# Loading x in two transfers, one for each sequence, with a semaphore for each

**Profiler page.** One profiled execution on the slowest core, in us unless ns is written; L12 is line 12 of the kernel. 1 busy time (PEld: TensorE's weight loads), 2 busy tenths in 40 slices (PEclk: granted clock), 3 DMA queues, 4 the chain that ended last, 5 costly groups with the idle time before them and its releaser, 6 DMA issues.

```text
span 134.7 us, 2591 instructions; the slowest of 8 cores (134.0 to 134.7 us)
## 1 busy us (share of the span) xinstructions
PE 119.8 (89%) x837; PEld 84.5 (63%) x837; DVE 106.4 (79%) x250; ACT 70.9 (53%) x152; POOL 68.4 (51%) x103
## 2 busy tenths in 40 slices
PE   6989999899999999979999999996879856998670
PEld 2357656675556656645698889994558533886550
DVE  1598999966853634388798898979999999999992
ACT  3257389866246585431195885765427342465320
POOL 7491069999500022022248501889948997072640
PEclk9999999999999999999999999999999999999996
DMA  3999980000000000000000048000570000000001
GB/s 102 211 262 304 298 320 17 9 3 0 5 0 0 15 0 0 5 0 0 0 2 5 0 107 200 7 5 0 128 186 0 0 0 0 0 0 5 0 25 56
DMA packets 4415, 7.67 MB, mean 57 GB/s; under 512 B 497, under 2 KB 3122, under 8 KB 4402
## 3 DMA queue, kind: packets, MB, share of 16 engines
q1 hardware_dynamic: 4256, 7.37, 20.1%
q10 hardware_dynamic: 146, 0.13, 0.4%
HBM read 5.07 MB, written 0.26 MB: 40 GB/s over the span
## 4 chain that ended last, share of the span: by engine, by line
PE 47%; DVE 24%; issue 17%; POOL 6%; DMA 4%; ACT 0%; SPq 0%; POOLq 0%
DVE h_hi L1075 13%; PE psum L510 6%; PE psum L592 4%; PE psum L611 4%; PE psum L568 4%; PE psum L741 4%; DMA par<-params 4%; PE psum L511 4%; PE psum L512 4%; PE psum L585 3%; PE psum L562 3%; PE psum L520 2%; PE psum L718 2%; DVE h_lo L1077 1%; PE psum L715 1%
## 5 line engine op out<-in xcount | busy, mean ns | idle before, releaser
L877 ACT ACTIVATE h_f<-psum,par 128x256 f32<-128x256 f32 (+1 forms) x48 | 25.9, 549 | 22.6 <-PE psum L512 22.6
L1077 DVE TENSOR_TENSOR h_lo<-h_f,h_hi 128x256 fp32r<-128x256 f32 (+1 forms) x48 | 31.8, 668 | 1.4
L1075 DVE CAST h_hi<-h_f 128x256 fp32r<-128x256 f32 (+1 forms) x42 | 22.3, 532 | 0.0
L718 PE MATMUL psum<-h_lo,w_hi 128*128 128x256 f32 (+1 forms) x48 | 16.8, 350 | 5.0 <-DVE h_lo L1077 5.0
L741 PE MATMUL psum<-idle_bf 128*128 128x512 bf16 x61 | 19.8, 429 | 1.2 <-DVE idle_bf L909 1.2
L426 POOL TENSOR_TENSOR rstd<-var_eps,minus_half 128x2 f32<-128x2 f32 x8 | 5.7, 712 | 28.8 <-DVE var_eps L926 28.7
L496 POOL TENSOR_TENSOR y_sb<-y_sb,gate_b 128x256 f32<-128x256 f32 (+1 forms) x11 | 13.0, 1181 | 11.2 <-ACT y_sb L887 9.0
L715 PE MATMUL psum<-h_hi,w_lo 128*128 128x256 f32 (+1 forms) x48 | 16.1, 336 | 2.1 <-DVE h_hi L1075 2.1
L1020 DVE TENSOR_REDUCE negmax<-psum 128x4 f32<-128x1024 f32 (+1 forms) x12 | 14.1, 1219 | 3.9 <-PE psum L568 3.9
L828 ACT ACTIVATE prob<-psum 128x768 f32<-128x768 f32 x16 | 12.2, 812 | 7.9 <-PE psum L592 7.9
L510 PE MATMUL psum<-f_t,w_hi 128*128 128x256 f32 (+1 forms) x48 | 16.1, 336 | 0.1
(11 more groups left out here) (198 smaller groups left out, 243.6 us busy)
## 6 DMA issues: line engine op xcount, KB each, us to landing
w_in<-w SPq DMA_DIRECT2D x8, 512.0 KB, 11.2
gate_b<-gT SPq DMA_DIRECT2D x16, 128.0 KB, 2.4
par<-params SPq DMA_DIRECT2D x1, 411.0 KB, 5.7
x_t<-x SPq DMA_DIRECT2D x1, 256.0 KB, 3.9
out<-acc SPq DMA_DIRECT2D x2, 128.0 KB, 1.9
par<-params ACTq DMA_DIRECT2D x1, 128.0 KB, 4.1
c_t<-ctx_t SPq DMA_DIRECT2D x1, 64.0 KB, 5.6
stacks<-nm SPq DMA_DIRECT2D x4, 16.0 KB
```

Source lines behind the costliest of these rows:

```text
L718: last = pe.matmul(dst, w2_hi[:, k, :], h_lo[:, c % HB, t], start=False, stop=(fb == FB - 1))
L877: act.activation(h_f[:, c % HB, t], src, ACT.Relu, bias=bias).then_inc(free[BANK["F1", c]], 1)
L1075: dve.tensor_copy(h_hi[:, c % HB, t], h_f[:, c % HB, t]).then_inc(hhi_made[False], 1)
L1077: dve.tensor_tensor(h_lo[:, c % HB, t], h_f[:, c % HB, t], h_hi[:, c % HB, t], ALU.subtract)\
```

**Timings so far.**

| what | value |
|---|---|
| time, median of 2 runs | 138.13 us (137.22 to 139.04) |
| the profiled execution: its own time | 136.45 us |
| its span on the slowest core (core 6) | 134.7 us (cores: 134.0 to 134.7) |
| mean granted TensorE clock, cores | 0.989 to 1.000 |
| PE / PEld busy | 119.8 us (89%) / 84.5 us (63%) |
| DVE / ACT / POOL busy | 106.4 us (79%) / 70.9 us (53%) / 68.4 us (51%) |
| x_t<-x, 256 KB, issue to landing | 3.9 us |
| par<-params on SPq, 411 KB, issue to landing | 5.7 us |
| par<-params on ACTq, 128 KB, issue to landing | 4.1 us |
| chain that ended last | PE 47%, DVE 24%, issue 17%, POOL 6%, DMA 4% |

**Computes.**

```python
x = x + attention(_layernorm(x), Wq, Wk, Wv, Wo, gamma, beta)   # causal, 16 heads of 8
x = x + cross_attention(ctx, ctx, _layernorm(x), ...)           # one head, 64 context rows
x = x + moe(_layernorm(x), Wr, br, W1, b1, W2, b2)              # 8 experts, 128 -> 512 -> 128
return x

def _layernorm(x, axis=-1, eps=1e-05):
    m = jnp.mean(x, axis=axis, keepdims=True)
    v = jnp.var(x, axis=axis, keepdims=True)
    return (x - m) / jnp.sqrt(v + eps)
```

**Modification.** The transfer of x is issued as two, one for each sequence (two tiles, 128 KB, 1 KB in each partition where one row was 2 KB), one after the other on SyncE's queue, ahead of the others as before. Each has a semaphore of its own. TensorE's eleventh filler waits for the first alone; the statistics of a sequence wait for their own transfer. All lists of steps stay as they were.

```diff
-        x_loaded, wqk_loaded, par_loaded, row_loaded, c_loaded = (
-            sem(f"{n}_loaded") for n in ("x", "wqk", "par", "row", "c"))
+        x_loaded = [sem(f"x_loaded_{b}") for b in range(B)]
+        wqk_loaded, par_loaded, row_loaded, c_loaded = (sem(f"{n}_loaded") for n in ("wqk", "par", "row", "c"))
...
         def _(sp):
-            sp.dma_start(x_t[:, :, :], x).then_inc(x_loaded, 16)
+            for b in range(B):
+                sp.dma_start(x_t[:, 2 * b:2 * b + 2, :], x[:, 2 * b:2 * b + 2, :]).then_inc(x_loaded[b], 16)
             sp.dma_start(par[:, W_V:N_PARAMS], params[:, W_V:N_PARAMS]).then_inc(par_loaded, 16)
             sp.dma_start(c_t[:, :], ctx_t).then_inc(c_loaded, 16)
...
             keep_warm(first, 10)
-            pe.wait_ge(x_loaded, 16)
+            pe.wait_ge(x_loaded[0], 16)
             keep_warm(first, 1)
...
                 if which == 0:
-                    dve.wait_ge(x_loaded, 16)
+                    dve.wait_ge(x_loaded[b], 16)
```

**Predicted.** The prediction had par and ScalarE's in-order work bound the start, then TensorE set the pace. x's gain of at most 0.1 us against 0.1 to 0.2 lost made 0.1 us slower likeliest: 138.2 us, between 136.7 and 139.3.

**After the run.** The kernel now needs 0.58% more time.

The change makes the kernel slightly slower: the ratio to the kernel before is 1.0058, with a 95% interval of 1.0029 to 1.0087. Over all 42 executions the median was 140.89 us (137.12 to 150.94) against 137.22 us (136.46 to 141.08), because in some of them the TensorE of one or a few cores had a lower mean granted clock, down to 0.79 of full speed, and these the ratio leaves out.

What follows compares the result with a forecast made beforehand.

Steps and rivals of the forecast that it cites:

- the sign: Whole kernel: 0 to 0.2 us slower, with 0.91 for within 2% and 0.05 for slower by over 2%.
- the size: At the kernel's end: 0.1 to 0.2 us of par's 0.44 us later issue would arrive.
- the cause of par's delay: On SyncE's queue: the second issue takes 0.41 to 0.44 us, and par is issued that much later.
- the sum: Whole kernel: x's gain of at most 0.1 us against 0.1 to 0.2 us lost; 0 to 0.2 us slower, likeliest 0.1.
- The path: Before the first query product: the chain runs through par and ScalarE's weight casts, not x; x gains at most 0.1 us.
- The rival: Before the first product: TensorE idle 0.8 us halves the clock, adding some 3 us, about 141.1 us; over 2% slower: 0.05.

**Why the prediction was right on the sign and its mechanism, and wrong on the size and the cause of par's delay.**

The measured outcome is a loss of 0.6% (ratio 1.0058, interval 1.0029 to 1.0087; 1.0082 when measured again). Its main cause is that splitting x makes the transfers behind it land later: par by 0.49 us in the mean of the 8 cores (6.75 to 7.24; in the second measurement 6.72 to 7.44) and the first quarter of w2, the experts' second weights, by 0.65 us (16.90 to 17.55; in the second 17.02 to 17.10). ScalarE waits for both, in order, and the earlier half of x sets free only a part of what par's delay costs. Why they land later is shown only in part.

**The forecast.** It was 138.2 us, between 136.7 and 139.3, from a sum that added 0.1 us to the kernel before. The measured 0.6% is about 0.8 us. Such a loss fits into the range because the range was made wide for the spread of the kernel's own runs; that says nothing for the sum.

**The path.** The prediction said that the chain runs through par and not x, since ScalarE casts w4 and the router weights before it may copy z, and that x gains at most 0.1 us. That held for most of the first pair of traces. Statistics began 0.53 us earlier (4.44 to 3.91, forecast 0.4 to 0.7), and the first query product came 0.42 us later (ScalarE's first copy of it 9.09 to 9.50). TensorE's idle time before the product rose to 1.04 us on the slowest core, and from 0.35 to 1.05 in the mean. But without the split x is not off the path everywhere. ScalarE copies z 0.73 us behind the start of its w4 cast where par is the later of the two, and 3.01 us behind the start of the statistics where x is. The x chain was the later one on 3 of 8 cores of the kernel before, and on 5 of 8 in its second trace, as on core 1 there, where ScalarE waited for the transposes:

```profile
7.77 0.38 ACT L806 ACTIVATE z<-psum 128x256 fp32r<-128x256 f32 x1 [0.31 <-PE psum L520]
```

Over five traces in which x came in one transfer of 2 KB rows (40 cores; one load more or another order of the expert weights in three of them) it was so on 25 cores, and on 1 of 32 in the four traces with the split. Between these two groups the statistics moved up by 0.63 us (4.49 to 3.86), par's landing back by 0.54 (6.74 to 7.27), and the first copied product back by only 0.28 (9.27 to 9.55). So the earlier half did win back about half of what par lost, 0.26 us of the 0.54 in this mean, and 0.07 and 0.12 in the two traces of the kernel before itself. The rest of its head start went into waiting.

**The size.** The prediction forecast that 0.1 to 0.2 us of the issue delay would reach the end, 0.1 in the likeliest case. Two terms failed. The delay by par was mis-sized: at the first product it measured 0.42 us in the mean of the first pair of traces, 0.58 in the second pair, and 0.28 between the larger groups. And the sum had no term for the expert weights: 2.5 MB lie in the queue up to w2's first quarter, and ScalarE does that cast ahead of the values and of the transposed rows of sequence 1. A copy that ScalarE makes after both waits, that of the second query/key part of sequence 1 (`QK.9`), starts when the later of two arrivals allows it. Over 61 traced cores of eight executions (granted clock 0.985 or more, expert transfers in the order of before) it started at max(first product copied + 15.7, first w2 cast + 8.0), with a standard deviation of 0.17 us, and the core's end came 109.5 us behind it, with one of 0.22 us. The three constants were fitted to these same cores, so this describes them and is no separate test. Two cores of the first pair of traces show the two arms. On core 4 par landed 0.16 us earlier with the change, but the first w2 cast came 0.87 us later, and the span rose by 1.2 us, from 134.0 to 135.2. ScalarE's timeline there, before:

```profile
16.74 0.63 ACT L856 ACTIVATE w_hi<-w_in 128x512 fp32r<-128x512 f32 x1 [2.15 <-DMA w_in<-w]
```

and with the change:

```profile
17.61 0.63 ACT L857 ACTIVATE w_hi<-w_in 128x512 fp32r<-128x512 f32 x1 [3.17 <-DMA w_in<-w]
```

In the second measurement it was the other arm: on core 5 par landed at 8.38, and that core was the slowest of its run with 136.4 us. The kernel's time is that of the slowest of eight such cores, so a landing that scatters over the cores costs more than its mean. That w2's wait costs time is also shown by an edit: with the expert weights issued in a mixed order, so that w2's first quarter came early, the kernel before had a mean core span of 134.76 us, against 135.17 as it was in the same group (twice the standard error: 0.14).

**The cause that was named.** The prediction put par's delay down to the second issue on SyncE's queue, 0.41 to 0.44 us of issuing. This step failed. With x whole and one tiny load more ahead of par, which delays the issue of par by 0.42 us and of the expert weights by 0.36 (the change: 0.46 and 0.47), the ratio was 1.0005 and, repeated, 0.9999 (intervals of 0.6% to either side); the mean span of the cores with a granted clock of 0.985 or more rose by 0.0 and 0.1 us (twice the standard error: 0.16 and 0.13). Par landed at 6.75 and 6.63 us in the mean of 8 cores, no later than in the kernel before. The packet records fit this: par's first packet starts at 3.28 us in the mean with the kernel before and at 3.28 with the change, and at 3.28 and 3.34 with the further issue, so par was waiting behind x in each of them, whenever it was issued. By that, the trace agrees with the Trainium skill, "DMA: Bandwidth & Descriptors", section "Queues, rings and completion order", which has each DMA engine take the descriptors of one ring in order.

What differs lies between par's first packet and its last, which ends at 6.41 us in the mean before and at 6.85 with the change. A part of it goes through a stretch of low throughput that the traced cores have at about 4.5 to 6 us, deep on some and shallow on others. Throughput on core 1 in slices of 0.35 us from 0 to 14 us, kernel before:

```profile
GB/s 0 0 0 0 23 79 129 234 301 342 297 369 325 189 104 159 223 233 211 152 176 246 246 234 187 199 339 316 351 421 386 351 281 234 164 258 328 269 398 351
```

and with the change:

```profile
GB/s 0 0 0 0 9 132 82 97 331 344 387 385 366 149 30 135 104 128 192 172 189 211 222 234 269 328 363 375 375 339 316 328 328 375 375 363 316 328 293 363
```

From the 14th to the 18th slice (4.55 to 6.3 us) the kernel before moves 189, 104, 159, 223 and 233 GB/s, the changed one 149, 30, 135, 104 and 128. Of par's 128 packets 52 had started by 4 us in the mean of the cores, and 36 with the change. It is tempting to take this for the reason, but it doesn't carry the delay alone: in the second run with one tiny load more only 34 had started by 4 us, and par's last packet ended at 6.27 us, earlier than in the kernel before. What holds over the traces is the delay itself. Par's last packet ended at 6.38 us in the mean of the 40 cores with x in one transfer of 2 KB rows, and at 6.84 on the 32 cores with the split (a standard deviation of 0.52 us in each group). Its mechanism stays open.

**What the split itself costs.** Cores that kept a mean granted clock of 0.985 or more had, over all executions of one group on one chip, a mean span of 134.61 us before, 134.82 with x in one transfer but in 1 KB pieces, and 135.12 with the change. So the pieces alone make 0.21 of the 0.51 us. The remaining 0.3 us (twice the standard error: 0.14) are shown only for the split as a whole: pieces and one issue more, the latter measured on another chip, add up to 0.2 to 0.3, not to 0.5. Whether two transfers of x cost more by their order (all partitions of the first half, then all of the second), by the second set of completions or by where the stretch of low throughput falls stays open; it wasn't tried. With the expert weights issued in a mixed order, so that ScalarE's w2 cast begins at 14.9 us and not at 17, the change still cost 0.35 us, so the w2 wait is not all of it. That these 0.35 us come by par alone isn't shown.

**The rival.** As the strongest way to a slower end the prediction named TensorE's longer idle time, should it bring down the clock through the query products, with 141.1 us. In the profiled execution of 137.23 us this wasn't so: on the slowest core the granted clock stood at 1.00 before, in and after the idle stretch. The windows of the changed kernel on core 1 (stretch, then busy us and count of PE, PEld, DVE, ACT, POOL; granted clock; DMA share; GB/s):

```profile
6.00:7.80 1.80, 1.80 (x10) 0.74 (x7) 1.35 (x4) 0.55 (x2) 1.80 (x3) 1.00 0.85 180
7.80:8.85 1.05, 0.01 (x1) 0.00 (x0) 0.47 (x2) 0.54 (x4) 1.05 (x1) 1.00 0.98 250
8.85:12.00 3.15, 3.15 (x21) 2.64 (x22) 2.95 (x9) 1.51 (x4) 1.03 (x3) 1.00 1.02 350
```

In other executions the clock did fall, and more often with the change. In the first measurement 28 of 344 core spans had a mean granted clock under 0.95 and in the second 2 of 96, against 12 of 744 with the kernel before; 19 of 42 executions of the changed kernel took over 142 us in the first measurement, and none of 41 of the kernel before. The median of all, 140.89 us, lies above the forecast's range and near the rival's 141.1. So the rival is refuted only for the executions that the ratio compares. Whether the longer idle stretch brings these falls isn't shown: with six fillers in place of three ahead of the first product, which shortened it from 1.25 to 0.47 us in the mean, there were 2 such cores of 96, as with the change alone beside it.

**What to carry to other kernels.**

Splitting a load so that its first half comes early pays only as far as that half's consumer sets the pace; here ScalarE had to wait for the next load in its own list, and most of the head start turned into idle time. Ask what stands in the queue behind the split load, and which of those landings ends a wait: they pay for the split, far downstream too (here a weight cast 10 us later), and with eight cores the widest scatter sets the time. To judge effects of half a per cent, compare beside the ratio the spans of all cores that kept their clock, over many executions measured together, since the same kernel differed by 0.46 us between two groups on one chip. Undo the split's ingredients one by one, for the obvious one (the further issue) cost next to nothing. And take the traces of several executions together before an arrival is called off the path: which of two loads came last changed from core to core.

**What the runs showed of the hardware.**

A lasting fall of TensorE's clock can come soon after a short idle stretch; that the idle stretch causes it isn't shown. In the changed kernel with the expert weights issued in a mixed order, core 5 was idle from 7.6 to 9.1 us, resumed with dense matmuls, and fell to half rate at about 11 us. It stayed there until about 35 us although it was busy throughout, and its span was 145.5 us against 134.2 to 135.2 on the others. Its windows:

```profile
7.60:9.10 1.50, 0.01 (x1) 0.01 (x1) 0.49 (x2) 0.98 (x4) 1.50 (x1) 1.00 0.97 229
9.10:11.00 1.90, 1.90 (x12) 1.65 (x13) 1.90 (x6) 1.08 (x3) 0.68 (x3) 0.93 0.96 304
11.00:20.00 9.00, 9.00 (x36) 6.18 (x35) 4.69 (x14) 6.48 (x17) 2.39 (x2) 0.50 0.96 308
20.00:35.00 15.00, 15.00 (x64) 8.27 (x61) 9.95 (x12) 4.94 (x11) 14.87 (x13) 0.51 0.04 16
35.00:50.00 15.00, 15.00 (x139) 9.68 (x138) 10.57 (x18) 7.59 (x15) 0.00 (x0) 1.00 0.01 4
```

That is 0.50 of full speed, 1.2 GHz for 2.4, and the mean granted clock of the core was 0.912. With the second half of x on ScalarE's queue, where TensorE waited 2.7 us for the first transposes on core 4, that core ran at 0.50 from 12 us to past 30 and took 149.7 us, in an execution of 151.51 us. The ratio of that run, 1.0465, comes from two other executions, of 144.17 and 145.42 us, with mean granted clocks of 0.952 to 0.997; how much of it is the late half of x and how much the clock isn't separated. The Trainium skill, "TensorE: Matmul & The Clock Gate", section "What's actually happening", has this clock as a gate with two rates that follows how busy the engine has been lately; the rates of 0.50 and 1.00 agree. Why the rate stayed down through more than 20 us of busy work, no run here settles.

The second half of x, issued by ScalarE at 1.73 us while SyncE's queue was full of par and weights, took 6.2 us to land on core 2 (128 KB), against 2.6 us for the first half on SyncE's queue. In the Trainium skill, "DMA: Bandwidth & Descriptors", section "Issuing engines are not separate DMA queues", transfers of different issuers share the same 16 DMA engines and interleave; the trace agrees in that the second half, on the other queue, landed at 7.95 us on core 2, amid the traffic of SyncE's queue.
